# Another order of TensorE's and ScalarE's steps in the table stage of a two-layer graph kernel

## What was changed

It gives `columns` on ScalarE the lag 0 and the last place in a step, and `turns` on TensorE the lag 0 and the place between `add_first` and `add_second`. The steps themselves, their tiles and their waits are the same.

```diff
         @block.scalar
...
-            skewed(act, GM, (columns, 1), (copy_sums, 3), (copy_bases, 1), (put_x1, 3), (exponent, 1), (normalise, 0), width=4)
+            skewed(act, GM, (copy_sums, 3), (copy_bases, 1), (put_x1, 3), (exponent, 1), (normalise, 0), (columns, 0), width=4)
...
         @block.tensor
...
-            skewed(pe, GM, (turns, 1), (project, 1), (back, 3), (add_first, 2), (add_second, 2), width=4)
+            skewed(pe, GM, (project, 1), (back, 3), (add_first, 2), (turns, 0), (add_second, 2), width=4)
```

## The computation

```python
h = jnp.maximum(_layernorm(x, axis=-1), 0.0)
bases = jnp.einsum('nc,bcd->nbd', h, bases_W).reshape(n, BASES * HEAD_D)   # 4 x 16
...
symadd = jax.ops.segment_sum(norm[:, None] * bases[row_sl], col_sl, num_segments=n)  # with self loops
...
w = h @ comb_W + comb_b
w = jax.nn.softmax(w.reshape(n, HEADS, BASES * N_AGG), axis=-1)            # 8 heads x 16
z = jnp.einsum('nhba,nbad->nhd', w, aggs).reshape(n, OUT_C)
x = x + (z + bias)
```

## Baseline

| | before |
|---|---|
| median of three runs | 6862.83 us (6850.55 to 6872.97) |
| profiled execution | 6876.61 us, its span 6875.3 us |
| TensorE matmul busy, whole span | 5833.0 us (85%) |
| VectorE busy, whole span | 5145.5 us (75%) |
| ScalarE busy, whole span | 3303.7 us (48%) |
| GpSimd busy, whole span | 4163.7 us (61%) |
| 900 to 1200 us, in the table stage: TensorE, VectorE, ScalarE, GpSimd busy | 243.59, 245.95, 171.53, 201.55 us |
| granted TensorE clock in that stretch | 0.98 of full speed |

### One profiled run, no edit

The page is one execution under the profiler, slowest core; times in us unless marked ns, Lnnn a source line. Parts: engine busy times, 40 slices in busy tenths (PEclk is TensorE's granted clock), DMA queues, the critical chain, the costliest instruction groups (busy, mean ns, idle before and its releaser), DMA issues. The chain is left out here.

```text
span 6875.3 us, 125885 instructions
## 1 busy us (share of the span) xinstructions
PE 5833.0 (85%) x35048; PEld 4400.1 (64%) x35048; DVE 5145.5 (75%) x13391; ACT 3303.7 (48%) x7356; POOL 4163.7 (61%) x4420
## 2 busy tenths in 40 slices
PE   7588888887899999966766779999997999999999
PEld 3377777776778778744444456666665666666666
DVE  7788888887999999977777757777775555555554
ACT  0155555554333333357777743333334555555555
POOL 0166666666755656557777757777755555555553
PEclk9799999999899999965555568998888999999999
DMA  0044444444333333358888853333335544554453
GB/s 5 25 148 151 150 150 146 146 148 148 97 93 93 95 91 95 91 185 299 298 296 299 296 173 101 97 98 95 95 78 154 155 154 154 154 154 155 154 158 119
DMA packets 664431, 996.00 MB, mean 145 GB/s; under 512 B 153871, under 2 KB 256164, under 8 KB 664314
## 3 DMA queue, kind: packets, MB, share of 16 engines
q1 hardware_dynamic: 563962, 787.37, 34.0%
q0 software_dynamic: 100352, 207.33, 12.4%
HBM read 530.31 MB, written 463.98 MB: 145 GB/s over the span
## 5 line engine op out<-in xcount | busy, mean ns | idle before, releaser
L1421 POOL DMA_INDIRECT e_rows<-normed,index x784 | 796.0, 1015 | 325.8 <-issue 235.4
L1907 PEld LDWEIGHTS n_ps_y<-n_w,n_hidden 128*128 128x128 f32 x6272 | 799.2, 191 | 286.9 <-issue 278.6
L1100 POOL DMA_INDIRECT md_mixed<-mixed,last x784 | 757.1, 966 | 301.8 <-issue 246.3
L1704 POOL DMA_INDIRECT n_attended<-attended,last x784 | 763.7, 974 | 231.2 <-issue 230.6
L920 DVE TENSOR_TENSOR e_prod<-e_target,e_ps_aggs 128x2048 f32<-128x2048 f32 x392 | 866.7, 2265 | 1.1 <-issue 1.1
L1907 PE MATMUL n_ps_y<-n_w,n_hidden 128*128 128x128 f32 x6272 | 846.7, 280 | 0.0
L1902 PE MATMUL n_ps_hid<-n_x3T,n_w 128*128 128x512 f32 x1568 | 797.4, 600 | 35.1 <-ACT n_x3T L1736 33.1
L989 PE MATMUL e_ps_sum<-ident,e_prod 128*128 128x128 f32 x6272 | 768.8, 284 | 14.8 <-DVE e_prod L920 11.8
L1742 ACT ACTIVATE n_hidden<-n_ps_hid,n_b 128x512 f32<-128x512 f32 x784 | 537.1, 685 | 473.2 <-PE n_ps_hid L1902 471.8
L989 PEld LDWEIGHTS e_ps_sum<-ident,e_prod 128*128 128x128 f32 x6272 | 737.0, 147 | 37.2 <-DVE e_prod L920 36.3
L858 POOL DMA_INDIRECT e_target<-targets,index x392 | 371.9, 949 | 350.0 <-PE e_ps_sum L989 245.5
(11 more groups left out here) (282 smaller groups left out, 13577.5 us busy)
## 6 DMA issues: line engine op xcount, KB each, us to landing
sources<-tb_source SPq DMA_DIRECT2D x196, 256.0 KB, 2.2
targets<-tb_weight SPq DMA_DIRECT2D x196, 256.0 KB, 2.4
x<-tb_x SPq DMA_DIRECT2D x196, 256.0 KB, 2.9
md_rows<-x SPq DMA_DIRECT2D x196, 256.0 KB, 5.0
x<-md_rows SPq DMA_DIRECT2D x196, 256.0 KB
hidden<-md_hidden SPq DMA_DIRECT2D x196, 256.0 KB
normed<-md_normed SPq DMA_DIRECT2D x196, 256.0 KB
skipped<-md_skipped SPq DMA_DIRECT2D x196, 256.0 KB
```

The costliest lines, as they stand in the source:

```text
L1100: pool.indirect_dma_start(mixed[:, slot, k, :], None, dram["mixed"], bass.IndirectOffsetOnAxis(ap=last_edge(keep, 2 * g + k // TILES, k % ...
L1421: pool.indirect_dma_start(rows[:, slot, k, :], None, dram["normed"], bass.IndirectOffsetOnAxis(ap=column_of(keep, GE, k // TILES, g, k % T ...
L1704: pool.indirect_dma_start(attended[:, slot, k, :], None, dram["attended"], bass.IndirectOffsetOnAxis(ap=last_edge(keep, 2 * g + k // TILES ...
L1907: last = pe.matmul(p_y[h][:, j, :], hidden[:, k, j * P:(j + 1) * P], w2[:, k, :], start=False, stop=(k == CH - 1 and j == TILES - 1))
```

## Measured

Slower: a run takes 1.2% more time than it did.

The changed kernel takes 6943.55 us (median of four runs, 6942.53 to 6946.76); the kernel before took 6859.51 us beside it (four runs, 6850.55 to 6872.97). The ratio is 1.0122, 95% interval 1.0107 to 1.0137: 84 us slower. The profiled execution took 6943.41 us, its span is 6942.1 us.

The account below looks back on a forecast made before the run. A loop through TensorE bounds the table stage; 2.84 us lost between the halves minus 1.93 us saved gives +0.9 us a pair, +88 us over 98 pairs, less a little for overlap: 6945 us, range 6900 to 6985.

Parts of the forecast that it names:

- The limit is a loop through TensorE: Table stage: projection, softmax, sums, turns and next projection form the limiting loop, 13.93 us a pair; VectorE, about 82% busy, waits.
- turns put where ScalarE is still normalising: Between the sum halves: ScalarE normalises until 711.48, the Relu copy ends at 712.08, the second turn near 712.85.
- The size of a step: Table stage: TensorE loses 2.84 us between the halves, saves 1.93 us at the old place: +0.9 us a pair.
- The way to the other side: ScalarE normalises over 1.1 us earlier, round trip partly hidden: some 0.2 us a pair won, 6843 us; no separate chance given.

## Looking back

### Why the prediction was right

In what follows, a turn is TensorE's transposing of one group's normalised tiles, the copy is ScalarE's Relu copy of a turned group, the halves are the two runs of summing matmuls (`add_first`, `add_second`), and a step is the time of one pair. A step is undisturbed where TensorE's clock stayed at full speed.

**The limit is a loop through TensorE.** The forecast said that projection, softmax, sums, turns and the next projection form one loop, and that VectorE, busy 82% of the time, waits for it. That held. TensorE's stop for the turns grew from 1.93 to 2.57 us, and the undisturbed step grew with it, from 13.89 to 14.63 us, while VectorE was busy 232.62 of 300 us instead of 245.95: it had the same work in more time. The Trainium skill (PSUM — Partial Sum Buffer, Engine vs sequencer instructions) says that ScalarE works strictly in order and that matmuls start and complete in program order. The trace agrees: in a step of the changed kernel the copy of the first turn begins at 718.74 us, behind the normalising, though that turn was done at 718.01, and the second half of the sums stands behind the second turn until 719.92, though the last of its products was done at about 718.73.

**The main cause: turns put where ScalarE is still normalising.** The forecast said that at the end of the first half ScalarE is still normalising the second group, behind the softmax's exponentials, so the copy of the first turn comes late and the second turn, which needs the same buffer, waits for it. The trace shows a wait of 1.46 us in place of 0.78 in the undisturbed steps. With ScalarE normalising and copying ahead of the exponentials, turns still between the halves, the kernel took 6864.49 us, the time of the kernel before (ratio 0.9997, 0.9987 to 1.0006). With the same advance of normalising alone and the turns in their old place it took 6866.96 us, as before. So the new place costs nothing by itself, and earlier normalising wins nothing by itself: the loss comes only where the turns stand between the halves and ScalarE normalises late.

**The size of a step.** The forecast took 2.84 us for the stop, against 1.93 us that the turns cost before, a loss of 0.9 us a pair. The stop measured 2.57 us, and the undisturbed step lost 0.74 us. Two overlaps make the difference in the stop: the sums resume 0.46 us after the second turn starts, not 0.63, and ScalarE begins the copy 3.08 us after it begins to normalise, not 3.18.

**A term that wasn't in the sum.** The clock was taken as unchanged. In the 94 steps from the fourth pair on TensorE's clock fell to its lower level (1.2 GHz of 2.4) 36 times instead of 13, each time in a step of about 15.5 us. At the old number of such steps the loss would be 81 x 0.74 = 60 us; the 23 more cost 23 x (15.53 - 14.63) = 21 us. Together 81 us, close to what the mean step shows, 94 x (14.97 - 14.12) = 80 us, and the 84 us of the medians. So the direction and the mechanism were forecast, but that 6945 us came so close to the measured 6943.55 is luck: two errors of opposite sign, an undisturbed step taken 0.17 us too dear and a clock left out. The clock's part went away together with the long wait, for with normalising and the copies moved ahead there were 13 falls again; why this step pattern has 36 is not shown.

**The way to the other side.** The forecast let ScalarE normalise earlier because it was "freed of the columns at the head of a step". That reading was wrong: its listing changed, its running order didn't. With the turns put back behind the sums and ScalarE listed as in the change, the kernel took 6871.42 us, ratio 1.0009 (1.0000 to 1.0019). The same holds for the words that ScalarE "now" copies only after all eight tiles: in the running loop it always did. The estimate that early inputs would win 0.2 us a pair wasn't borne out either: with inputs early, a step was 13.87 us against 13.89. What did win was to have no round trip in one place at all: with the first turn between the halves and the second behind them, neither waited, an undisturbed step took 13.20 us, and the kernel took 6828.64 us, 0.9945 of before (0.9929 to 0.9962).

### What to carry to other kernels

In a software pipeline over engines that work in order, a step moved ahead of its inputs, or of the engine that empties its buffer, waits there, and all that stands behind it waits too; look up when that engine is free before moving it. Ready inputs alone win nothing, either: two steps that share one buffer paid their round trip here at both places (6866.01 and 6864.49 us). Put other work between the two, and the copy runs under it (6828.64 us). Write out the running order of each engine, for a change of lags and list positions together can be no change at all.

### What the runs showed of the hardware

The granted clock was no simple matter of how busy TensorE was. With the two turns apart it had no wait at them and was busy 257.75 of 300 us, against 243.59 before (a part of that is matmuls stretched by the lower clock), and yet the clock fell 40 times in the 94 steps instead of 13 and the mean granted clock was 0.95 instead of 0.98. With both turns between the halves but their tiles early, it fell 13 times, as before. Nor does a fall have one price: a step with one was longer by 15.55 - 13.89 = 1.66 us before, by 15.53 - 14.63 = 0.90 us in the changed kernel, where the stretched first half hides the wait for normalising, and by 14.27 - 13.20 = 1.07 us with the turns apart.

The Trainium skill (Perfetto Trace Analysis, Matmul Optimizations) advises matmuls back to back in batches, since the engine scales its power with its use. The broken run of sums alone didn't bring more falls here (13 with the tiles early), and removing the waits at the turns didn't bring fewer (40). What sets the number of falls stays open; no run here isolates it.
